# Token loop of a state-space scan: another order, four exponent banks, and one whole-array product per step

## What was changed

The drive moves behind the read-out and the fills in each step, and has one pair of banks (4 and 5) in place of two; it waits for the additions of the token before. The fills go round four banks (0 to 3) and wait for the exponential of four fills ago. Ahead of each pair of fills, from the second chunk on, stands a float32 product of the identity with 256 columns of a weight matrix. It goes into the bank that the pair then overwrites, and nobody reads it.

```diff
--- before.py
+++ after.py
@@ -1073,6 +1073,10 @@
             pair_of_groups, kb = divmod(two, FILLS // QD)
             return 2 * pair_of_groups + n, kb
 
+        def fill_bank(f):
+
+            return f % 4
+
         def padded_head(act, g):
             act.wait_ge(xt_ready, unit_no("a3", g) + 1)
             if g >= 2:
@@ -1125,9 +1129,15 @@
                                       xc_t[:, q, h, b * SEQ:(b + 1) * SEQ], start=h == 0, stop=h == 1)
                 m.then_inc(ss["proj_psum"], 1)
 
+            whole = w["a3_wout"].rearrange("p h d -> p (h d)")
+
             def fill_two(f):
 
                 c = f // FILLS
+                if c:
+
+                    pe.wait_ge(ss["decay"], f - 3)
+                    pe.matmul(bank[:, fill_bank(f), 0:DI], ident[:, :], whole, start=True, stop=True)
                 if f == 0:
                     pe.wait_ge(ss["a_moved"], AS_MOVED)
                 for dd in range(8):
@@ -1136,10 +1146,10 @@
                         if dd == 0:
                             if kb == 0:
                                 pe.wait_ge(ss[f"dt_in{dg}"], 16 * PARTS * (c + 1))
-                            if f:
-                                pe.wait_ge(ss["decay"], f - 1 + n)
+                            if f >= 4:
+                                pe.wait_ge(ss["decay"], f - 3 + n)
                         rows = slice(QUAD * dg, QUAD * dg + ROWS_K)
-                        m = pe.matmul(bank[:, n, dd * 64:(dd + 1) * 64], a_stat[rows, kb * 8 + dd, :],
+                        m = pe.matmul(bank[:, fill_bank(f + n), dd * 64:(dd + 1) * 64], a_stat[rows, kb * 8 + dd, :],
                                   dt_mov[rows, :, kb * 8 + dd].rearrange("r (t a) -> r a t", a=PAIRS),
                                       start=True, stop=True)
                         if dd == 7:
@@ -1150,12 +1160,12 @@
                 sc, tq = divmod(s_, SUB)
                 if tq == 0:
                     pe.wait_ge(ss[f"u_in{sc % 2}"], 16 * 4 * (sc // 2 + 1))
-                if s_ >= 2:
-                    pe.wait_ge(ss["h"], 2 * (s_ - 1))
                 for pair in (0, 2, 1, 3):
                     pg, pp = divmod(pair, 2)
+                    if s_ and pp == 0:
+                        pe.wait_ge(ss["h"], 2 * s_ - 1 + pg)
                     rows = slice(64 * pg, 64 * pg + ROWS_K)
-                    m = pe.matmul(bank[:, 2 + pg + 2 * (s_ % 2), pp * DI:(pp + 1) * DI], b_stat[rows, sc % 2, 2 * tq + pp, :],
+                    m = pe.matmul(bank[:, 4 + pg, pp * DI:(pp + 1) * DI], b_stat[rows, sc % 2, 2 * tq + pp, :],
                                   u_mov[rows, sc % 2, 2 * tq + pp, :], start=True, stop=True)
                 m.then_inc(ss["b"], 1)
 
@@ -1205,13 +1215,13 @@
             pe.wait_ge(ss["c_raw"], GROUPS)
             for s_ in range(SEQ):
                 c, tt = divmod(s_, CH)
-                if s_ + 1 < SEQ:
-                    drive(s_ + 1)
                 if s_:
                     read_out(s_ - 1)
                 if c + 1 < NCH:
                     for k in range(fills_by(tt - 1) if tt else 0, fills_by(tt), 2):
                         fill_two((c + 1) * FILLS + k)
+                if s_ + 1 < SEQ:
+                    drive(s_ + 1)
                 if c and tt == 4:
                     turn(c - 1)
                 if c and tt == 6:
@@ -1275,7 +1285,7 @@
                 dg, kb = fill_place(f)
                 k8 = dg * (FILLS // QD) + kb
                 to = decay[c % 2].rearrange("p a t d u -> p (a t) (d u)")[:, :, 16 * k8:16 * (k8 + 1)].rearrange("p x (d u) -> p x d u", u=2)
-                act.activation(to, bank[:, f % 2, :].rearrange("p (d x u) -> p x d u", d=8, u=2), ACT.Exp).then_inc(ss["decay"], 1)
+                act.activation(to, bank[:, fill_bank(f), :].rearrange("p (d x u) -> p x d u", d=8, u=2), ACT.Exp).then_inc(ss["decay"], 1)
 
             def take_turned(c):
                 act.wait_ge(ss["gt_psum"], c + 1)
@@ -1449,7 +1459,7 @@
                     of = slice(2 * n, 2 * n + 2)
                     dve.wait_ge(ss["ah"], 2 * s_ + 1 + n)
                     now = hstate[:, s_ % 2, of, :]
-                    dve.tensor_tensor(now, bank[:, 2 + n + 2 * (s_ % 2), :].rearrange("p (a d) -> p a d", d=DI), now, ALU.add)\
+                    dve.tensor_tensor(now, bank[:, 4 + n, :].rearrange("p (a d) -> p a d", d=DI), now, ALU.add)\
                        .then_inc(ss["h"], 1)
 
             def gate(c, n):
```

## The program it belongs to

```python
def step(h, inp):
    xt, Bt, Ct, dtt, det = inp
    h = jnp.where(det, jax.lax.stop_gradient(h), h)
    A_bar = jnp.exp(A[None] * dtt[:, :, None])
    h = A_bar * h + dtt[:, :, None] * Bt[:, None, :] * xt[:, :, None]
    yt = jnp.einsum('bdn,bn->bd', h, Ct)
    return (h, yt)
```

## Baseline

| what | before |
|---|---|
| time, median of 2 runs | 2381.47 us (2374.98 to 2387.97) |
| profiled execution, its own time | 2376.05 us |
| its span | 2374.3 us |
| mean granted TensorE clock | 0.770 |
| PE busy (share of the span) | 2000.9 us (84%) |
| DVE busy | 1441.7 us (61%) |
| ACT busy | 890.6 us (38%) |

### One profiled run, no edit

One profiled execution on the slowest core, in us unless ns is written; L12 is line 12 of the kernel. 1 busy time (PEld: TensorE's weight loads), 2 busy tenths in 40 slices (PEclk: granted clock), 3 DMA queues, 4 the chain that ended last, 5 costly groups with the idle time before them and its releaser, 6 DMA issues.

```text
span 2374.3 us, 41887 instructions
## 1 busy us (share of the span) xinstructions
PE 2000.9 (84%) x15732; PEld 1256.1 (53%) x15732; DVE 1441.7 (61%) x3752; ACT 890.6 (38%) x1506; POOL 214.1 (9%) x215
## 2 busy tenths in 40 slices
PE   2699986778875777899998639999999999879996
PEld 1467763455553454567776324444444444337775
DVE  5844446666566455422334729999999999943332
ACT  1344432333432333343332544444444444223331
POOL 0310000100000000000001410100101001000000
PEclk9899996878988778899999855555555555569998
DMA  6000002222002122100001451121111121200000
GB/s 252 0 1 0 0 28 60 49 56 43 2 0 58 39 59 58 48 1 0 0 0 38 120 112 41 39 46 43 42 43 40 44 44 43 78 27 1 0 0 18
DMA packets 172382, 93.31 MB, mean 39 GB/s; under 512 B 89312, under 2 KB 166032, under 8 KB 171408
## 3 DMA queue, kind: packets, MB, share of 16 engines
q1 hardware_dynamic: 171432, 91.08, 15.6%
q10 hardware_dynamic: 816, 0.39, 0.1%
HBM read 68.09 MB, written 22.96 MB: 38 GB/s over the span
## 4 chain that ended last, share of the span: by engine, by line
PE 46%; issue 32%; DVE 14%; DMA 3%; ACT 2%; POOL 2%; SPq 1%; POOLq 0%; DVEq 0%; ACTq 0%
PE bank L811 10%; PE bank L794 9%; PE bank L1172 6%; PE bank L1142 6%; PE bank L1158 4%; DVE arena L1452 3%; DVE arena L1445 3%; ACT arena L1278 1%; DVE arena L491 1%; PE bank L467 1%; DMA arena<-arena 1%; PE bank L1092 1%; DMA arena<-k_scr 1%; POOL rstd L261 1%; PE bank L1186 1%
## 5 line engine op out<-in xcount | busy, mean ns | idle before, releaser
L811 PEld LDWEIGHTS bank<-arena 128*128 128x128 f32 x3520 | 418.8, 196 | 57.8 <-issue 40.5
L811 PE MATMUL bank<-arena 128*128 128x128 f32 x3520 | 424.6, 280 | 16.2 <-DVE y L979 14.6
L1278 ACT ACTIVATE arena<-bank 128x512 f32<-128x512 f32 x512 | 277.9, 594 | 390.3 <-PE bank L1142 390.3
L794 PE MATMUL bank<-normed_t,arena 128*128 128x512 f32 x896 | 409.9, 606 | 7.3 <-DVE arena L922 4.4
L1445 DVE TENSOR_TENSOR arena<-arena 128x512 f32<-128x512 f32 x512 | 328.8, 683 | 77.8 <-ACT arena L1278 43.3
L976 DVE SCALAR_TENSOR_TENSOR y<-bank,gates,y 128x128 f32<-128x128 f32 x480 | 135.2, 344 | 348.3 <-PE bank L811 346.4
L1142 PEld LDWEIGHTS bank<-arena 18*128 18x128 bf16 x4096 | 201.7, 115 | 250.4 <-ACT arena L1278 184.1
L1452 DVE TENSOR_TENSOR arena<-bank,arena 128x512 f32<-128x512 f32 x512 | 328.0, 682 | 0.0
L1142 PE MATMUL bank<-arena 18*128 18x64 bf16 x4096 | 275.9, 281 | 54.6 <-DMA arena<-dtp_scr 28.7
L1172 PE MATMUL bank<-arena 128*32 128x256 f32 x2048 | 276.8, 634 | 2.1 <-DVE arena L1452 2.1
L794 PEld LDWEIGHTS bank<-normed_t,arena 128*128 128x128 f32 x896 | 167.2, 194 | 188.9 <-issue 175.7
(11 more groups left out here) (266 smaller groups left out, 1969.9 us busy)
## 6 DMA issues: line engine op xcount, KB each, us to landing
arena<-q_scr SPq DMA_DIRECT2D x48, 192.0 KB
arena<-k_scr SPq DMA_DIRECT2D x48, 192.0 KB
arena<-dtp_scr SPq DMA_DIRECT2D x192, 48.0 KB
arena<-up_scr SPq DMA_DIRECT2D x128, 72.0 KB
arena<-bp_scr SPq DMA_DIRECT2D x128, 36.0 KB
arena<-in_f_up SPq DMA_DIRECT2D x2, 2048.0 KB
arena<-in_f_down SPq DMA_DIRECT2D x2, 2048.0 KB
q_scr<-arena SPq DMA_DIRECT2D x8, 384.0 KB, 2.6
```

What stands on the lines that cost most here:

```text
L794: pe.matmul(bank[:, u % 4, :], up[:, u * P:(u + 1) * P], normed_t[:, :], start=True, stop=True)\
L811: m = pe.matmul(bank[:, 4 + i % 2, t_ * D:(t_ + 1) * D], hidden(k, i, f, slice(t_ * P, (t_ + 1) * P)), down[:, (h0 + f) * D:(h0 + f + 1) * ...
L1278: act.activation(to, bank[:, f % 2, :].rearrange("p (d x u) -> p x d u", d=8, u=2), ACT.Exp).then_inc(ss["decay"], 1)
```

## Expected

The prediction took the token loop to be bound by TensorE and VectorE almost equally; 2381 + 220 for the product - 20 for removed TensorE waits gave about 2580 us, with a range of 2338 to 2620 us.

## On the chip

New time over old: 1.0984, so slower.

The changed kernel takes 2612.57 us (median of 2 runs, 2611.57 to 2613.58) against 2381.47 us: a ratio of 1.0984, 95% interval 1.0921 to 1.1047, about 231 us more.

The account below looks back on a forecast made before the run.

Parts of the forecast that it names:

- The product can't be hidden at this clock: Token loop: 240 products in TensorE's own queue add 205 to 240 us, hidden only at the higher clock.
- two nearly equal limits: Token loop, about 672 us: TensorE busy 58.5 of 60 us and VectorE 57.5, at granted clock 0.50.
- The price of one product: TensorE's queue in the token loop: one 256-column product costs 0.85 to 1.0 us, 240 times, 205 to 240 us.
- the sum: Whole kernel, if the clock stays low: 2381 + 220 - 20 = about 2580 us.
- the discount: Product in TensorE's queue: put at 0.85 to 1.0 us, against 1.22 us for the float32 projection of two 128-column products.
- The credit of 20 us for the order and the banks: Token loop: new order and four exponent banks remove TensorE's waits, 1.5 to 3 us in 60, some 20 us.
- VectorE's floor of 2.57 us a step: Each token-loop step: VectorE's four passes of 0.64 us each take about 2.57 us.
- the other case: Token loop: product lifts clock to 2.4 GHz, only VectorE's idle is won back, about 2345 us; within 2% had 0.36.
- 6% of the loop: VectorE's idle share of the token loop, all that is won back if the clock rises, giving about 2345 us.
- The clock stays low: Token loop: a product filling a quarter of a step was doubted to lift the clock from 0.50, 1.2 GHz.

## Review

### Why the prediction was right

The change put a float32 product of 128 rows, 128 columns and 256 moving columns into each pair of fills of the token loop, 240 in all, and the kernel went from 2381.47 to 2612.57 us. The main cause of the measured time is the product's own time in TensorE's queue at a clock that stays at 1.2 GHz. With the product taken out of the changed kernel, and all else left, it took 2354.2 us against 2374.62 us before on the same chip (ratio 0.9921, 0.9894 to 0.9948). With the product alone put into the kernel before, it took 2627.86 us. So the product cost 253 us by itself and 258 us on top of the rest of the change. The time lies within the stated range, but only 7 us under its upper end of 2620 us.

- **The product can't be hidden at this clock.** The prediction took the loop to have two nearly equal limits, so that time added to TensorE shows in full. It did: TensorE went from 58.53 to 59.95 us busy in 60, VectorE from 57.53 to 42.16, and the loop grew by 258 us, of which 11 us are a wait for a transfer in its second step.
- **The price of one product.** This term was mis-sized: it was put at 0.85 to 1.0 us, 220 us in the sum, and measured as 1.15 us in TensorE's queue and 253 to 258 us in all. The prediction derived it from a float32 projection in the trace of before, two products of 128 columns with four weight loads. That projection held the queue for 1.16 us (1905.64 to 1906.80 us), and the new product, with as many columns in all and half the weight loads, held it for 1.15 us: no row was behind the discount. Nor is the price columns alone, for with a quarter of the columns the product still held 0.62 us, of which two weight loads are 0.50 us. With 258 us in place of 220 the sum would be 2619 us; its starting point, 2381 us, was some 7 us above the 2374.62 us of eight later runs.
- **The credit of 20 us for the order and the banks.** The size held: 20.4 us without the product. The prediction had it as TensorE's waits in the loop, and there, behind the first 16 tokens, it was 15.4 us (577.6 us against 593.0 us). Two effects that it did not name make up the rest, so that the sum meets 20 us is in part luck. Ahead of the loop, the first 32 fills and exponentials had taken turns on two banks and with four ran without a gap: 37.8 us from the first fill to the first addition before, 21.6 us after. And 9.6 us of that went into the loop's second step, whose drive stood behind fills that waited for the transfer of their inputs.
- **VectorE's floor of 2.57 us a step.** This reading failed: the records of passes overlap at their ends, and the passes repeat every 0.60 us, so four of them take 2.40 us. It did no harm, for the other case was worked out from VectorE's idle time. That was put at 6% of the loop; most stretches show it (56.0 to 56.6 us busy of 60), but the one quoted, 57.53 us, gives 4%.
- **The clock stays low.** The prediction's other case was that the product lifts the clock to 2.4 GHz and is then hidden behind VectorE. It doubted this, from a stretch of close-packed bfloat16 products on 96 and 128 rows that had stayed at 0.50. The doubt held, though that stretch is another mix and no proof, and it did not see how near the other case was: the changed kernel's own trace has five short rises of the clock in the loop. Windows around one of them:

```profile
...
1913.00:1914.00 1.00, 1.00 (x8) 0.50 (x2) 0.50 (x1) 0.00 (x0) 0.00 (x0) 0.50 0.15 57
1914.00:1915.00 1.00, 1.00 (x13) 0.48 (x13) 0.80 (x2) 0.00 (x0) 0.00 (x0) 0.68 0.32 82
...
1916.00:1917.00 1.00, 1.00 (x12) 0.39 (x6) 1.00 (x2) 0.68 (x2) 0.00 (x0) 1.00 0.50 79
...
1918.00:1919.00 1.00, 1.00 (x10) 0.20 (x8) 1.00 (x3) 1.00 (x2) 0.00 (x0) 0.52 0.52 81
1919.00:1920.00 1.00, 1.00 (x6) 0.50 (x2) 1.00 (x3) 0.07 (x1) 0.28 (x1) 0.50 0.39 61
...
```

and the timeline there:

```profile
...
1911.20 1.22 PE L1196 MATMUL bank<-arena 128*128 128x128 f32 x4
...
1912.35 1.08 PE L1182 MATMUL bank<-arena 128*32 128x256 f32 x8
...
1915.71 0.64 PE L1182 MATMUL bank<-arena 128*32 128x256 f32 x8
...
1916.28 0.70 PE L1140 MATMUL bank<-arena,ident 128*128 128x256 f32 x2
...
1918.10 1.08 PE L1182 MATMUL bank<-arena 128*32 128x256 f32 x8
...
1921.65 1.08 PE L1182 MATMUL bank<-arena 128*32 128x256 f32 x8
...
```

TensorE had just done a whole-array projection (L1196) beside a read-out and the product; but that projection comes once in each chunk, and most chunks show no rise, so it is not shown to be the cause. The clock went to 1.00 between 1914 and 1915 us and was down again by 1919. In between, one step took 2.39 us from read-out to read-out (1915.71 to 1918.10), with the product in it; the next, at 0.50, took 3.55 us. So the other case was sound as a mechanism: in that step, at 2.4 GHz, the product was hidden behind VectorE. The clock did not stay up. With two products a step it did for the most part (0.82 to 1.00 from 1460 to 2180 us), and that kernel took 2494.13 us: 118 us better than with one product, and still 120 us behind the kernel without any change, for two products leave TensorE at 2.82 us a step at the high clock, and the clock fell back in between, so that the loop took 3.15 us a step (806.8 us for 256).

The Trainium skill's page "TensorE: Matmul & The Clock Gate", section "What's actually happening", says that "the default state is throttled, and activity releases the throttle". The trace agrees that more whole-array work releases it, but busy time alone did not: TensorE was busy 59.95 of 60 us at 0.50. Here the measurement decides.

### What to carry to other kernels

Work that is added to keep TensorE's clock up is paid at the lower clock until the clock does rise, so a dose that is too small costs its full price: here one product a step cost 253 to 258 us, and two cost less than one. Read the granted clock of the stretch before believing that such work is free, and try the larger dose before giving the idea up. When spare banks are added, look at the stretch ahead of the loop too, where two engines may be taking turns, and at what the work behind it then waits for: here four banks took 16.2 us off that stretch, and 9.6 us of them went into a wait for a transfer right behind it.

### What the runs showed of the hardware

- From 1460 to 2240 us of the changed kernel TensorE was busy at least 59.90 of every 60 us, and the granted clock was 0.50 to 0.53. The mix in that loop was 18-row products, four column groups of 32, and one whole-array float32 product in 3.56 us. With two such products a step, the granted clock was 0.82 to 1.00 in each 60 us from 1460 to 2180 us.
- Two products a step took less time than one: 806.8 us from first to last addition (1406.0 to 2212.8) against 929.2 us.
- A float32 product with 64 moving columns held the queue for 0.62 us and one with 256 columns for 1.15 us, at 0.50. The two weight loads of the short one took 0.50 us together.
- VectorE's pass of 128x512 float32 has a median of 0.68 us in the records, but such passes follow each other by 0.60 us.
